# Layer norm of a fused transformer block on 8 cores: centring moved to VectorE, quantised-x evacuation to ScalarE, stores to the load queue, weights asked for at the start, gate weights folded on GpSimd

**Profile.** The page is one execution under the profiler, slowest core; times in us unless marked ns, Lnnn a source line. Parts: engine busy times, 40 slices in busy tenths (PEclk is TensorE's granted clock), DMA queues, the critical chain, the costliest instruction groups (busy, mean ns, idle before and its releaser), DMA issues.

```text
span 1557.0 us, 24575 instructions; the slowest of 8 cores (1538.7 to 1557.0 us)
## 1 busy us (share of the span) xinstructions
PE 1177.6 (76%) x9088; PEld 654.9 (42%) x9088; DVE 727.5 (47%) x1247; ACT 606.7 (39%) x929; POOL 207.9 (13%) x143
## 2 busy tenths in 40 slices
PE   2222247888888888852666429999999999999987
PEld 1111026566666666630222114444444444444443
DVE  4443456666676767652445533344333333334411
ACT  2433223556565565653666671222222221222200
POOL 3451150322223222220000000000000000000000
PEclk9655559999999999986888759999999999999988
DMA  7759821545546445437677660111111100110010
GB/s 177 193 133 184 191 68 42 163 125 151 171 126 182 146 140 174 125 121 243 230 236 245 215 208 1 34 35 35 35 34 35 35 20 16 34 35 28 28 51 31
DMA packets 44819, 174.10 MB, mean 112 GB/s; under 512 B 5664, under 2 KB 7968, under 8 KB 38560
## 3 DMA queue, kind: packets, MB, share of 16 engines
q1 hardware_dynamic: 34272, 141.08, 30.5%
q0 software_dynamic: 10432, 31.46, 8.2%
HBM read 162.03 MB, written 20.97 MB: 118 GB/s over the span
## 4 chain that ended last, share of the span: by engine, by line
PE 60%; DVE 12%; issue 9%; DMA 8%; ACT 7%; POOL 3%; SPq 0%; DVEq 0%; POOLq 0%; ACTq 0%
PE psum L1478 13%; PE psum L1480 13%; PE psum L1491 7%; PE psum L1493 7%; PE psum L617 5%; ACT slab L1322 4%; PE psum L625 4%; PE psum L822 4%; DVE m L1064 3%; DMA xq_scr<-xqt 3%; POOL xb L501 2%; DMA slab<-wu_l 2%; PE psum L1465 2%; DMA xb<-x_other 1%; DVE smax L933 1%
## 5 line engine op out<-in xcount | busy, mean ns | idle before, releaser
L1478 PE MATMUL psum<-WG,XQ 128*128 128x512 fp8e4 x1024 | 400.2, 391 | 73.3 <-DVE H L1394 45.4
L1480 PE MATMUL psum<-WU,XQ 128*128 128x512 fp8e4 x1024 | 399.4, 390 | 0.0
L1331 ACT ACTIVATE sg_sb<-psum,gsc 128x512 f32<-128x512 f32 x128 | 86.7, 684 | 481.8 <-PE psum L1478 481.8
L1491 PE MATMUL psum<-WD,xh 128*128 128x512 fp8e4 x512 | 197.8, 386 | 6.4 <-DVE yb L1424 6.4
L1493 PE MATMUL psum<-WD,xh 128*128 128x512 fp8e4 x512 | 197.8, 386 | 0.0
L1478 PEld LDWEIGHTS psum<-WG,XQ 128*128 128x128 bf16 x1024 | 102.7, 100 | 201.6 <-issue 90.8
L1394 DVE SCALAR_TENSOR_TENSOR H<-psum,usc,sg_sb 128x512 f32<-128x512 f32 x128 | 95.9, 749 | 194.2 <-ACT sg_sb L1331 194.2
L617 PE MATMUL psum<-XN,Wqkv 128*128 128x128 bf16 x2112 | 135.9, 225 | 51.8 <-DVE lsf L1015 25.1
L1480 PEld LDWEIGHTS psum<-WU,XQ 128*128 128x128 bf16 x1024 | 102.4, 100 | 123.8 <-issue 12.6
L617 PEld LDWEIGHTS psum<-XN,Wqkv 128*128 128x128 bf16 x2112 | 127.1, 101 | 57.4 <-issue 57.0
L1383 DVE TENSOR_SCALAR xh<-psum 128x1024 bf16<-128x1024 f16 x64 | 41.3, 686 | 220.9 <-PE psum L1465 220.9
(11 more groups left out here) (164 smaller groups left out, 1460.2 us busy)
## 6 DMA issues: line engine op xcount, KB each, us to landing
slabA<-wg_l SPq DMA_DIRECT2D x32, 512.0 KB, 6.0
slabA<-wu_l SPq DMA_DIRECT2D x32, 512.0 KB, 6.9
slabA<-wd_l SPq DMA_DIRECT2D x32, 512.0 KB, 6.4
slab<-wg_l SPq DMA_DIRECT2D x16, 1024.0 KB, 7.3
slab<-wu_l SPq DMA_DIRECT2D x16, 1024.0 KB, 8.5
slab<-wd_l SPq DMA_DIRECT2D x16, 1024.0 KB, 7.7
xb<-x_own SPq DMA_DIRECT2D x16, 512.0 KB, 11.2
xb<-x_other SPq DMA_DIRECT2D x16, 512.0 KB, 11.3
```

The source lines that it names most:

```text
L1478: gi = e.matmul(bg[:, :], XQ[:, t % 4, kk, :], WG[:, kk, sl], start=(kk == 0), stop=(kk == 7))
L1480: ui = e.matmul(bu[:, :], XQ[:, t % 4, kk, :], WU[:, kk, sl], start=(kk == 0), stop=(kk == 7))
L1491: e.matmul(pd[:, 0:512], xh[:, k % 2, kc, :], WD[:, kc, 0:512], start=(kc == 0), stop=(kc == 31))
```

**Starting point.**

| what | us |
|---|---|
| median of 3 runs (lowest, highest) | 1555.59 (1555.51, 1557.63) |
| the profiled execution, its own time | 1558.93 |
| its span, slowest core (all cores: 1538.7 to 1557.0) | 1557.0 |
| busy over the span: PE, DVE, ACT, POOL | 1177.6, 727.5, 606.7, 207.9 |

**Computes.**

```python
xn = layernorm(x)                                  # x: (4, 4096, 1024) f32, no affine
return x + attention(xn) + ffn(xn)

# attention: qkv = xn @ qkv_w; 16 heads of 64, local window of 128 keys in blocks of 256
# pooled = xn.reshape(B, 64, 64, D).mean(axis=2)   # 64 latent chunks of the whole sequence
# rq = xn @ rq_w; rk, rv = split(pooled @ rkv_w); remote = softmax(rq rk) rv @ rout_w
# gate = sigmoid(local @ gl_w + remote_h @ gr_w)   # per head, gl_w and gr_w: (64, 1)
# out = (gate * local + (1 - gate) * remote_h) @ out_w

def act_quant(x):
    scale = 127.0 / max(|x|, over the row, at least 1e-5)
    return clip(round(x * scale), -128, 127) / scale
# ffn: down(silu(gate(q(xn))) * up(q(xn))), inner width 4096, weights rounded to -1, 0, 1
```

**Patch.** The subtraction of the mean goes from GpSimd to VectorE, straight behind the statistics of its group. The evacuation of quantised x goes from VectorE to ScalarE, into four buffers instead of two, and its store goes to the load queue (SyncE), behind the load that reuses the tile's buffer. GpSimd asks for all weights at its start: `qkv_w` in three column blocks, the value columns first, then the four others. The gate weights are made on GpSimd alone, a product and six halving additions for each of ten rows, as soon as the value columns and the constants are there. The constants are asked for after tile 8 instead of tile 12.

```diff
--- before.py
+++ after.py
@@ -153,7 +153,6 @@
     obuf = NEXT("obuf", [128, 2, D], F32)
     XR0 = cursor[0]
     xres = NEXT("xres", [128, 2, D], F32)
-    wvf = NEXT("wvf", [128, 8, NH], F32)
     smax = NEXT("smax", [128, 2, 4], F32)
     lm = NEXT("lm", [128, 4], F32)
     lr = NEXT("lr", [128, 4], F32)
@@ -179,9 +178,8 @@
     xb = AT("xb", [128, NXB, D], F32, ROLL0)
     xnb = AT("xnb", [128, 3, D], BF16, ROLL0 + 4096 * NXB)
     assert ROLL0 + 4096 * NXB + 6144 <= ROLL1
-    xqt = AT("xqt", [128, 2, D], BF16, XR0)
-    wtmpA = AT("wtmpA", [128, NH, HD], F32, XR0 + 4096)
-    wtmpB = AT("wtmpB", [128, NH, HD], F32, ROLL1)
+    xqt = AT("xqt", [128, 4, D], BF16, XR0)
+    wtmp = AT("wtmp", [128, NH, HD], F32, ROLL1)
     rkvw = AT("rkvw", [128, 8, 2 * LD], BF16, OB0)
     CX0 = OB0 - 3 * 2048 - 4096
     Wrout = AT("Wrout", [128, 2, D], BF16, CX0)
@@ -248,12 +246,11 @@
     xqt_mm = sem("xqt_mm")
     x_evac = sem("x_evac")
     xq_evac = sem("xq_evac")
-    xq_out = sem2("xq_out")
+    xq_out = [sem("xq_out%d" % i) for i in range(4)]
     ones_ready = sem("ones_ready")
+    wv_in = sem("wv_in")
     wq_in = sem("wq_in")
-    wr_in = sem("wr_in")
-    gd_mul = sem("gd_mul")
-    gd_sum = sem("gd_sum")
+    gd_step = sem("gd_step")
 
     GROUPS = [list(range(0, 5))] + [list(range(a, a + 4))
                                     for a in range(5, 33, 4)]
@@ -283,7 +280,12 @@
                     e.wait_ge(xn_ready, j - NXB + 1)
             e.dma_start(out=xb[:, j % NXB, :],
                         in_=x_src(j)).then_inc(x_in[j % NXB], 16)
-            if j == 12:
+            i = j - NXB - 1
+            if 0 <= i < NT:
+                e.wait_ge(xq_evac, i + 1)
+                e.dma_start(out=xq_scr[i, :, :], in_=xqt[:, i % 4, :]
+                            ).then_inc(xq_out[i % 4], 16)
+            if j == 8:
                 for dst, src in [
                     (lmask_t[:, :, :], lmask[:, :, :]),
                     (latmask_t[:, :, :], latmask[:, :, :]),
@@ -321,10 +323,11 @@
             e.tensor_scalar(out=ve[:, b, 0:m], in0=mvv[:, b, 0:m, 1],
                             scalar1=EPS, scalar2=None,
                             op0=Alu.add).then_inc(ve_ready, 1)
-            if g >= 1:
-                for j in GROUPS[g - 1]:
-                    if is_own(j):
-                        xq_copy(e, j - 1)
+            for k in own:
+                e.tensor_scalar(out=xb[:, js[k] % NXB, :],
+                                in0=xb[:, js[k] % NXB, :],
+                                scalar1=mvv[:, b, k, 0:1], scalar2=None,
+                                op0=Alu.subtract).then_inc(z_ready, 1)
             e.wait_ge(sd_ready, g + 1)
             e.reciprocal(out=r0[:, 0:m], in_=sd[:, b, 0:m]).then_inc(ln_step, 1)
             n += 1
@@ -384,28 +387,20 @@
                                        op0=Alu.mult,
                                        op1=Alu.mult).then_inc(sq_ready, 1)
 
-        for n in range(10):
-            e.wait_ge(gd_mul, n + 1)
-            dst = wvf[:, n, :] if n < 8 else (bvg, rbg)[n - 8][:, :]
-            e.tensor_reduce(out=dst, in_=(wtmpA, wtmpB)[n % 2][:, :, :],
-                            axis=AX.X, op=Alu.add).then_inc(gd_sum, 1)
-        e.wait_ge(gd_sum, 8)
-        e.tensor_copy(Wvg[:, :, :], wvf[:, :, :])
-
-    def xq_copy(e, i):
-
-        e.wait_ge(xqt_mm, i + 1)
-        if i >= 2:
-            e.wait_ge(xq_out[i % 2], 16 * (i // 2))
-        e.tensor_scalar(out=xqt[:, i % 2, :], in0=pb[6 + i % 2].bitcast(F16),
-                        scalar1=H_OFF, scalar2=None,
-                        op0=Alu.subtract).then_inc(xq_evac, 1)
 
     def act_ln(e):
         def x_copy(j):
             e.wait_ge(xt_mm, j + 1)
             e.copy(XN[:, j, :, :].rearrange("p a n -> p (a n)"),
                    pb[j % 4].bitcast(BF16)).then_inc(x_evac, 1)
+
+        def xq_copy(i):
+
+            e.wait_ge(xqt_mm, i + 1)
+            if i >= 4:
+                e.wait_ge(xq_out[i % 4], 16 * (i // 4))
+            e.activation(out=xqt[:, i % 4, :], in_=pb[6 + i % 2].bitcast(F16),
+                         func=AFT.Copy, bias=-H_OFF).then_inc(xq_evac, 1)
 
         for g, js in enumerate(GROUPS):
             m = len(js)
@@ -417,6 +412,9 @@
                 for j in GROUPS[g - 1]:
                     if j <= NT and j >= 1:
                         x_copy(j)
+                for j in GROUPS[g - 1]:
+                    if is_own(j):
+                        xq_copy(j - 1)
             e.wait_ge(rr_ready, g + 1)
             for k, j in enumerate(js):
                 if j >= 3:
@@ -481,51 +479,45 @@
                     inst.then_inc(xqt_mm, 1)
 
     def pool_ln(e):
-        w3 = qkv_w.rearrange("(c p) n -> c p n", p=128)
-        for g, js in enumerate(GROUPS):
-            if g < 8:
-                e.dma_start(out=Wqkv[:, g, :],
-                            in_=w3[g, :, :]).then_inc(wq_in, 16)
-            if g == 4:
-                e.dma_start(out=rkvw[:, :, :], in_=rkv_w.rearrange(
-                    "(c p) n -> p c n", p=128)).then_inc(wr_in, 16)
-                e.dma_start(out=Wrout[:, :, :], in_=rout_w.rearrange(
-                    "(c p) n -> p c n", p=128)).then_inc(wr_in, 16)
-                e.dma_start(out=Wrq[:, :, :], in_=rq_w.rearrange(
-                    "(c p) n -> p c n", p=128)).then_inc(wr_in, 16)
-                e.dma_start(out=Wout[:, :, :], in_=out_w.rearrange(
-                    "(c p) n -> p c n", p=128)).then_inc(wr_in, 16)
-            for k, j in enumerate(js):
-                if is_own(j):
-                    e.wait_ge(mean_ready, g + 1)
-                    e.tensor_scalar(out=xb[:, j % NXB, :],
-                                    in0=xb[:, j % NXB, :],
-                                    scalar1=mvv[:, g % 2, k, 0:1],
-                                    scalar2=None,
-                                    op0=Alu.subtract).then_inc(z_ready, 1)
-            if g >= 1:
-                for j in GROUPS[g - 1]:
-                    if is_own(j):
-                        i = j - 1
-                        e.wait_ge(xq_evac, i + 1)
-                        e.dma_start(out=xq_scr[i, :, :], in_=xqt[:, i % 2, :]
-                                    ).then_inc(xq_out[i % 2], 16)
+        w3 = qkv_w.rearrange("(c p) n -> p c n", p=128)
+        for c in (2, 1, 0):
+            e.dma_start(out=Wqkv[:, :, 1024 * c:1024 * c + 1024],
+                        in_=w3[:, :, 1024 * c:1024 * c + 1024]
+                        ).then_inc(wv_in if c == 2 else wq_in, 16)
+        e.dma_start(out=rkvw[:, :, :], in_=rkv_w.rearrange(
+            "(c p) n -> p c n", p=128)).then_inc(wq_in, 16)
+        e.dma_start(out=Wrout[:, :, :], in_=rout_w.rearrange(
+            "(c p) n -> p c n", p=128)).then_inc(wq_in, 16)
+        e.dma_start(out=Wrq[:, :, :], in_=rq_w.rearrange(
+            "(c p) n -> p c n", p=128)).then_inc(wq_in, 16)
+        e.dma_start(out=Wout[:, :, :], in_=out_w.rearrange(
+            "(c p) n -> p c n", p=128)).then_inc(wq_in, 16)
+
 
         e.wait_ge(const_in, 16 * 10)
-        e.wait_ge(wq_in, 16 * 8)
-        for n in range(10):
-            if n >= 2:
-                e.wait_ge(gd_sum, n - 1)
-            if n < 8:
-                row = Wqkv[:, n, 2048:3072]
+        e.wait_ge(wv_in, 16)
+        n = 0
+        for r in range(10):
+            if r < 8:
+                row, dst = Wqkv[:, r, 2048:3072], Wvg[:, r, :]
             else:
-                row = (vb, routb)[n - 8][:, :]
+                row, dst = (vb, routb)[r - 8][:, :], (bvg, rbg)[r - 8][:, :]
+            if n:
+                e.wait_ge(gd_step, n)
             e.tensor_tensor(
-                out=(wtmpA, wtmpB)[n % 2][:, :, :],
+                out=wtmp[:, :, :],
                 in0=row.rearrange("p (h d) -> p h d", h=NH),
-                in1=glgr[:, 1 if n == 9 else 0, :].unsqueeze(1).broadcast_to(
-                    [128, NH, HD]), op=Alu.mult).then_inc(gd_mul, 1)
-        e.wait_ge(wr_in, 16 * 4)
+                in1=glgr[:, 1 if r == 9 else 0, :].unsqueeze(1).broadcast_to(
+                    [128, NH, HD]), op=Alu.mult).then_inc(gd_step, 1)
+            n += 1
+            for w in (32, 16, 8, 4, 2, 1):
+                e.wait_ge(gd_step, n)
+                out = wtmp[:, :, 0:w] if w > 1 else dst.unsqueeze(2)
+                e.tensor_tensor(out=out, in0=wtmp[:, :, 0:w],
+                                in1=wtmp[:, :, w:2 * w],
+                                op=Alu.add).then_inc(gd_step, 1)
+                n += 1
+        e.wait_ge(wq_in, 16 * 6)
```

**Outcome.** Change in run time: -3.5%.

The changed kernel takes 1502.11 us (median of 4 runs, 1498.15 to 1504.41) against 1555.59 us for the kernel before in the same runs: a ratio of 0.965, 95% interval 0.962 to 0.968, 53.5 us less. Some runs, here one of the kernel before with 1610.61 us, fell into a slower state with a lower granted clock on one die, and they are left out of every time and ratio in this document. The profiled execution has a span of 1499.2 us on its slowest core, core 1 (1491.0 to 1499.2 over the cores), at a granted TensorE clock of 0.914, where before had 1557.0 us on core 0.

What follows compares the result with a forecast made beforehand. Four costs off layer norm's chain sum to about 120 us, but transfers (158 us of full work) bound its end near 158 us instead of 216: 58 to 62 us saved, 1555.6 - 60 = 1496 us, between 1478 and 1520 us.

Steps and rivals of the forecast that it cites:

- The direction and the time: Whole kernel: 58 to 62 us saved, 1496 us, between 1478 and 1520 us; chance of faster by over 0.2%: 0.95.
- The later stages: Stages behind layer norm: they move up unchanged when layer norm ends near 158 us instead of 216.
- The four costs on the chain: Layer norm: subtraction, store of quantised x, late x tiles and gate weights hold the stage; the change takes all off the chain.
- the sum of about 120 us: Layer norm: 40 us from own groups with 31, 21 and 29 us from the other costs, before transfers limit it.
- the term that was largest: Own groups of layer norm: 10 us back in each of four groups, 40 us.
- The subtraction: Own groups of layer norm: GpSimd's 2.83 us a tile, three in a row on the chain; 10 us back in each group.
- The wait of 30.7 us for one store: Layer norm: store of quantised x, in one queue with the big weight loads, counted as 31 us to gain.
- the 21.1 us for late x tiles: Layer norm: wait for the last x tiles, asked for late because of the store, counted as 21 us.
- The gate weights: Tail of layer norm: begin when all qkv_w is there, 187 us, and end at 216 us; 29 us to gain.
- The bound: Layer-norm transfers: 158 us of full work in 230 us, so its end not much before 150 us, put near 158 us.
- The way to the other side: Layer norm: weights crowd out x tiles, stores block loads, gate weights end after 220 us; about 1562 us; slower: chance 0.03.
- GpSimd's seventy steps of gate weights: Gate weights on GpSimd: seventy dependent steps at over 2 us each, ending after 220 us.

**Why the prediction was right on the time and wrong on the bound.**

**Main cause.** The kernel became 53.5 us faster (1555.6 to 1502.1 us), because the layer norm ended 53.6 us earlier: attention starts at 169.1 instead of 222.7 us. The trace shows where in the stage this lies. The halo tile and the 16 own tiles fill the first four groups; the statistics of the fifth group, of tiles of the other half, were done at the same time in both kernels, and those of the last group were not. From the chains of waits (start us, us, what), before first and then after:

```profile
127.80 0.24 DVE mvv L318 x2
...
198.07 0.24 DVE mvv L318 x2
```

```profile
127.73 0.24 DVE mvv L320 x2
...
159.34 0.24 DVE mvv L320 x2
```

From the fifth group to the last it was 70.3 us before and 31.6 us after, 38.7 us gained: the waits of 30.7 us for one store of quantised x and of 21.1 us for the late x tiles behind it were gone, and 10.8 us for x tiles stood in their place. From the last group to attention it was 24.6 us before and 9.7 us after, 14.9 us gained: the gate weights had left the tail. Over the eight cores the last step of the fifth group's statistics starts at 125.3 to 127.9 us before and at 126.3 to 128.4 us after, so the own groups gave nothing.

Runs with single parts say what each can do. The stores of quantised x on the load queue, put into the kernel before alone, brought attention 29.7 us earlier (27 us of the time, the largest part measured and half of the gain). The subtraction on VectorE, put there alone, gave 14.9 us (16 us of the time). The gate weights made as before, put back into the kernel after, cost 11.2 us (11 us of the time). That these add up to 55.8 us, near the 53.6 us, is chance and no account of the gain: the first two were measured in the kernel before, where they shortened own groups, and in the kernel after the own groups were no shorter. Nor is the asking for all weights at the start likely to be without a share: with the stores alone, the last of `qkv_w` came only at 169.0 us and the gate weights behind it. That part, the evacuation on ScalarE, its four buffers and the earlier constants were not run alone, and the kernel after was not run with the subtraction back on GpSimd.

**The direction and the time.** 1496 us was forecast, between 1478 and 1520 us; 1502.1 us came. Attention was expected some 58 to 62 us earlier, and came 53.6 us earlier. The later stages moved up nearly unchanged, as said: from the start of attention to the first FFN matmul before took 511.7 us and after 511.2 us.

**The four costs on the chain.** Three of the four left the chain with a gain, but the sum of about 120 us was twice what came, and the term that was largest gave nothing; that the time still fell into the range is in part luck.

- The subtraction was to give 10 us a group, 40 us in all. Moved alone, it shortened a group from 28.0 to 23.9 us. The term was mis-sized because a group had a second cost in it, the stores: each stood behind four subtractions of 2.8 us in GpSimd's order, and VectorE waited 72.5 us in all for buffers of quantised x. The stores alone brought a group to 21.7 us. With both and all weights asked for at once, the gain of the own groups was gone: VectorE then waited 39.0 us for own x tiles (0.7 us before), nearly as much as the 41.8 us that it had waited for buffers beside the longest store.
- The wait of 30.7 us for one store and the 21.1 us for late x tiles were added up, 52 us; 38.7 us came. With the stores alone moved, both went from the chain, but a wait for `qkv_w` until 169.0 us took their place.
- The gate weights were put at 29 us, from 187 to 216 us. Their last sum in the kernel before ended at 220.3 us, but until 200.5 us VectorE still worked on x tiles, in the shadow of which two products were ready, and ScalarE until 205.3 us; only 15 us stood behind that. Made as before in the kernel after they cost 11.2 us. Time from first to last instruction was taken for time on the chain.

**The bound.** This is the step that failed. The forecast cut the 120 us down by reasoning that the transfers, 158 us of full work in the first 230 us, let the stage end at about 150 us at the earliest and near 158 us in fact. The engines had 148 us of full work up to 164 us, and ScalarE ended its last tile at 166.6 us, which looks like a match. But with one column block of `qkv_w` left out, 4.2 MB of reads, 12 us of full work went, and the time stayed (ratio 0.964 against 0.965); attention came 4.7 us earlier. The engines of that kernel were busy 51% and 64% of the stretches from 100 to 140 us. As a floor the 150 us stood, but total bytes do not set the end. VectorE hardly does either: with its 11 us of subtractions left out the time was 1501.1 us.

What the transfers did do is hold the own groups: from 20 to 120 us the engines were full (98% or more in each stretch of 20 us), and x tiles came late beside the weights. With the same bytes but the weights asked for one by one, the fifth group's statistics were done 13.6 us earlier.

**What the trace shows in its place.** The chain of the kernel after goes in turns: x tiles land, VectorE takes their statistics, ScalarE evacuates the last group's banks, the tiles' buffers come free, and only then are the next x tiles asked for. The load queue's own instructions (start us, us, what) show the gap:

```profile
61.45 2.47 SPq L281 DMA_DIRECT2D xb<-x_own  x1
86.37 0.33 SPq L286 DMA_DIRECT2D xq_scr<-xqt  x1
86.79 0.55 SPq L281 DMA_DIRECT2D xb<-x_own  x1
...
97.72 0.33 SPq L281 DMA_DIRECT2D xb<-x_other  x1
113.59 0.33 SPq L286 DMA_DIRECT2D xq_scr<-xqt  x1
114.01 0.38 SPq L281 DMA_DIRECT2D xb<-x_other  x1
```

Nothing is issued from 63.9 to 86.4 us and from 98.1 to 113.6 us; the store that ends each gap waits for an evacuation on ScalarE, which stands behind four other evacuations and the next group's statistics. An own tile then takes long to land, 25.8 us in the median against 11.2 us before and 17.0 us with the weights asked for one by one, so the weights in flight are a large part of it. The Trainium skill, DMA: Bandwidth & Descriptors, section Queues, rings and completion order, says that each DMA engine takes turns between the queues that have work, packet by packet; by that rule weights and x tiles share the engines, and the trace agrees with the sharing, with the wait for x tiles at 28.0 us while all weights are outstanding and at 17.4 us when they are asked for one by one. Less crowding alone is worth little, though: that paced kernel took 1495.7 us, a ratio of 0.962 against 0.965, which the intervals do not tell from the kernel after. That the bytes do not set the end is shown by the run with fewer bytes; that the turns do is read from the trace and not shown, and which wait in a turn would have to go was not tried.

**The way to the other side** did not come. It held that all weights asked for at once crowd out the x tiles, that stores block the loads behind them, and that GpSimd's seventy steps of gate weights, over 2 us each, end after 220 us. The seventy steps took 66 us, 0.9 us each and 6.6 us a row, and were done at 130.6 us; moved early, even a way that is three times as long a row as the 2.1 us before ends long before the stage does. The crowding of x tiles was real (25.8 us to land) and with it went what the own groups gain in the runs with one part, but the stage still got 54 us shorter behind them.

**What to carry to other kernels.**

A small store that frees a buffer does not belong in a queue behind big loads, nor behind an engine's compute: here moving it alone saved 27 us of 1555. Add up a chain's waits only where they do not shadow each other, and take a part's share from what stands behind the last thing that ends without it. Parts measured alone in the kernel before need not keep their gain together: compare the same point of the work, such as the end of a group, in both traces. A DMA share near 90% is not yet a bound by bytes: take some bytes out, and see whether the end moves.

**What the runs showed of the hardware.**

- With the engines full, issuing on the load queue itself slows down: the ten small constant loads took from 8.1 to 37.6 us to issue in the kernel after, between 0.7 and 3.4 us each and one 8.3 us, against 0.43 us each in the kernel before, where they were issued later, from 42.9 us on. The load of the next x tile stood behind them until 37.7 us; what that cost the kernel no run here shows.
- Small VectorE operations stretch while GpSimd computes. In the kernel after, a product of 128x4 elements took 1.83 us, where the same product in the kernel before took 0.17 us; GpSimd was making the gate weights then. From the chain of the kernel after:

```profile
111.55 1.83 DVE tt L335
```

The Trainium skill, SBUF — State Buffer, section Who interferes with whom, says that a VectorE instruction with two SBUF inputs contends with a GpSimd instruction that reads SBUF, and one with a single input, outside its fast modes, does not. The trace agrees on these: the product has two inputs, and the statistics, with one, took 687 ns after and 685 ns before. Some small TENSOR_SCALARs with one input stretched too, one of them to 1.07 us against 0.17 us before, and no run here shows whether they ran in a fast mode.

- The subtraction of 128x1024 f32 took 2.83 us on GpSimd and 0.76 us on VectorE. The Trainium skill, GPSIMD Engine Reference, section Engine selection, calls one-input elementwise work on GpSimd roughly line-rate; here it was 3.7 times as slow as on VectorE, and the measurement decides.
